# A four-block graph network on one core: the node update made inside the edge pass, query and key weights as one matrix, mean sums as fused passes

## The edit

- Edge pass: for each group it also loads the four node tiles of h and of x, makes h @ Wu + x + bu (transposes, copy, product, two adds) and stores it as the new x without the sum.
- The scores use one matrix, made once as Wq times the transpose of (Wk scaled by Wa and 128 ** -0.5): the product of f with ni times this matrix is summed over features by a column of ones. The key product and the scaled copy of q go; the product is now made right behind f, and the scores lag two groups in place of three.
- Score pass: it loads that x, adds the sum to it on VectorE and stores the total.
- Attention pass: it loads this total, and what is left is the layer norm, its transpose, the product with the GCN weights and one store.
- The two mean sums are `graph_pass` with a zero seed, scaled by 1/degree as they leave PSUM and stored in the row order of the other tables; `sum_over_nodes` and the scaling in `sage_pass` go. The planning of the steps drops or gains the small tables that this asks for.

```diff
 # steps of the kernel
-sum_over_nodes(k, t0, k.agg)
+graph_pass(k, t0, k.agg, k.mean_scale, own=False)
 sage_pass(k, t0, w["self0"], w["neigh0"], b["b0"], t1)
-sum_over_nodes(k, t1, k.agg)
+graph_pass(k, t1, k.agg, k.mean_scale, own=False)
 sage_pass(k, t1, w["self1"], w["neigh1"], b["b1"], t0, ins["x"], r0)
-edge_pass(k, t0)
-score_pass(k, k.elu_out)
-attention_pass(k, t0, k.elu_out, r0, r1, t1)
+edge_pass(k, t0, r0, r1)
+score_pass(k, r1, r0)
+attention_pass(k, r0, t1)
 ...
 # graph_pass, ScalarE
             def begin(lap, n):
-                r = n % RING
-                act.wait_ge(k.sp_dma[r].sem, k.sp_dma[r].at((lap * 2 + n // RING + 1) * (16 * loads)))
-                first = (n % 2) * GT
-                act.copy(k.ps[:, first:first + GT, 0:D], seed[:, r]).then_inc(seeded.sem, 1)
+                r, first = n % RING, (n % 2) * GT
+                if own:
+                    act.wait_ge(k.sp_dma[r].sem, k.sp_dma[r].at((lap * 2 + n // RING + 1) * (16 * loads)))
+                act.copy(k.ps[:, first:first + GT, 0:D], seed[:, r] if own else seed[:, :, :]
+                         ).then_inc(seeded.sem, 1)
 ...
 # sage_pass, ScalarE (and the transpose of TensorE reads ab in place of mean)
-            def means(t):
-                ...
-                for q in range(GT):
-                    ins = act.activation(mean[:, b, q, :], ab[:, t.r, q, :], ACT.Copy,
-                                         scale=k.mean_scale[:, bass.ds(t.g * GT + q, 1)])
 ...
 # score_pass, VectorE, after the one-hots of each half region of four steps
+                        at = bass.ds(need[3 + half], BLOCK)
+                        dve.wait_ge(added.sem, adds + (region * 2 + half))
+                        dve.tensor_tensor(total[:, at], sums[:, at], addend[:, at], ALU.add).then_inc(added.sem, 1)
 # score_pass, the SP queue
+            def load(lap, n):
+                r = n % RING
+                sp.wait_ge(finished.sem, finished.at(lap * UNROLL + (n - RING + 1)))
+                sp.dma_start(block_of(addend, r), rows(tiles, (lap * UNROLL + n) * GT, GT)
+                             ).then_inc(k.sp_dma[r].sem, 16)
 ...
 # attention_pass
-        loads = [(hb, h), (ab, agg), (xb, x)]
-            def first(t):
-                ...
-                act.copy(h_t[:, b], bank(k, b)).then_inc(s.in_copied.sem, 1)
-            def turn(t):
-                ...
-                    mm = pe.transpose(bank(k, b)[:, q, :], hb[:, t.r, q, :], k.ident[:, :])
-            def multiply(t):
-                ...
-                    mm = pe.matmul(bank(k, 4 + b)[:, q, :], h_t[:, b, q, :], k.w["u"][:, :],
-                                   start=True, stop=True)
-            def weigh(t):
-                ...
-                ins = dve.tensor_tensor(xb[:, t.r], ab[:, t.r], xb[:, t.r], ALU.add)
-            def bias(t):
-                ...
-                dve.tensor_tensor(yb[:, t.r], bank(k, 4 + t.b), k.b["u"][:, :, :], ALU.add
-            def total(t):
-                ...
-                dve.tensor_tensor(yb[:, t.r], yb[:, t.r], xb[:, t.r], ALU.add).then_inc(s.x_ready.sem, 1)
             def moments(t):
-                dve.wait_ge(s.x_ready.sem, t.done)
-                norm.moments(dve, yb, t)
+                dve.wait_ge(k.sp_dma[t.r].sem, t.landed(1))
+                norm.moments(dve, xb, t)
-        node_pass(k, loads, [(ob, out), (yb, x_out)], ...
+        node_pass(k, [(xb, x)], [(ob, out)], ...
 ...
 # edge_pass, the SP queue: besides the edge attributes and z
+                    for buf, of in ((node_h, h), (node_x, x)):
+                        sp.dma_start(buf[:, t.r], rows(of, t.g * GT, GT)).then_inc(k.sp_dma[t.r].sem, 16)
+                    sp.dma_start(rows(x_out, t.g * GT, GT), node_x[:, t.r]).then_inc(k.sp_second[t.r].sem, 16)
 # edge_pass, TensorE
+                def turn_nodes(t):
+                    pe.wait_ge(s.mm_read.sem, t.prior)
+                    for q in range(GT):
+                        mm = pe.transpose(bank(k, B_NODE)[:, q, :], node_h[:, t.r, q, :], k.ident[:, :])
+                    mm.then_inc(s.h_t.sem, 1)
+                def multiply_nodes(t):
+                    pe.wait_ge(s.h_copied.sem, t.done)
+                    for q in range(GT):
+                        mm = pe.matmul(bank(k, B_NODE)[:, q, :], node_t[:, q, :], k.w["u"][:, :], start=True,
+                                       stop=True)
+                    mm.then_inc(s.mm2_done.sem, 1)
 ...
-                    pe.wait_ge(s.q_ready.sem, t.prior)
-                    pe.matmul(ps[:, B_Q, :], k.w["q"][:, :], ni_t[:, t.r, :], start=True,
-                              stop=True).then_inc(s.h_t.sem, 1)
+                    pe.wait_ge(s.prod_ready.sem, t.prior)
+                    pe.matmul(ps[:, B_R, :], k.w_score[:, :], ni_t[:, t.b, :], start=True, stop=True)
 ...
-                    pe.matmul(ps[:, B_K, :], k.w["k"][:, :], f_t[:, t.r, :], start=True,
-                              stop=True).then_inc(s.k_ready.sem, 1)
-                by_groups(k, pe, (3, score), (2, key), (1, project), (0, turn))
+                by_groups(k, pe, (2, score), (1, multiply_nodes), (1, project), (0, turn), (0, turn_nodes))
 # edge_pass, ScalarE
-                    act.activation(q_t[:, t.b, :], ps[:, B_Q, :], ACT.Copy, scale=scale
+                    act.copy(node_t[:, :, :], bank(k, B_NODE)).then_inc(s.h_copied.sem, 1)
 ...
-                by_groups(k, act, (3, scores), (1, exponentials), (0, copy))
+                by_groups(k, act, (1, copy_nodes), (2, scores), (1, exponentials), (0, copy))
 # edge_pass, VectorE
-                    dve.tensor_tensor(prod[:, t.b, :], q_t[:, t.b, :], ps[:, B_K, :], ALU.mult
+                    dve.tensor_tensor(prod[:, t.b, :], f_t[:, t.r, :], ps[:, B_R, :], ALU.mult
+                def nodes(t):
+                    dve.wait_ge(s.mm2_done.sem, t.done)
+                    dve.tensor_tensor(node_x[:, t.r], bank(k, B_NODE), node_x[:, t.r], ALU.add
+                                      ).then_inc(s.mm_read.sem, 1)
+                    dve.wait_ge(s.mm_read.sem, t.done)
+                    dve.tensor_tensor(node_x[:, t.r], node_x[:, t.r], k.b["u"][:, :, :], ALU.add
+                                      ).then_inc(s.x_ready.sem, 1)
 ...
-                by_groups(k, dve, (3, masked), (2, product), (3, results), (1, features), (0, copy))
+                by_groups(k, dve, (3, results), (2, masked), (1, nodes), (1, features), (0, copy))
 ...
```

More of the change, by code:

```diff
@@ L29 @@
 RING = 7
-SPARE = 16
 HALF = 4
@@ L826, in plan_steps @@
         jk128 = sb("jk128", [P, STEPS])
-        row = sb("row", [1, 6, STEPS])
+        row = sb("row", [1, 2, STEPS])
         row_i = sb("row_i", [1, 3, STEPS], I32)
         ls_row = sb("ls_row", [1, 512])
-        trash_i = sb("trash_i", [1, STEPS], I32)
         tile_row = sb("tile_row", [1, 3, STEPS], I32)
@@ L925, in _ @@
                 c.mark(dve.tensor_tensor(jk[:, :], k_f[:, :], ik[:, :], ALU.subtract))
[L926 to L933, removed]
+                c.mark(dve.tensor_scalar(row[:, 1, :], ik[0:1, :], float(TILES - 1), None, ALU.min))
                 c.wait()
                 c.mark(dve.tensor_scalar(jk128[:, :], jk[:, :], float(P), None, ALU.mult))
-                dve.tensor_tensor(row[:, 3, :], jk[0:1, :], row[:, 2, :], ALU.subtract)
                 c.mark(dve.tensor_copy(row_i[:, 0, :], row[:, 1, :]))
@@ L980, in _ @@
                 c.wait()
[L982 to L1013, removed]
@@ new lines, in _ @@
+                new, slot = half_row[:, 0, :], half_row[:, 1, :]
+                part_i, turn_i = half_i[:, 0, :], half_i[:, 1, :]
+                dve.memset(new[:, 0:1], 0.0)
+                c.mark(dve.tensor_tensor(new[:, 1:], group[:, 1:], group[:, 0:halves - 1], ALU.not_equal))
+                c.mark(dve.tensor_scalar(part_i, group, float(RING - 2), None, ALU.add))
+                c.wait()
+                c.mark(dve.scalar_tensor_tensor(new, group, 2.0, new, ALU.is_ge, ALU.mult))
+                c.mark(dve.tensor_scalar(turn_i, part_i, float(-(-65536 // RING)), None, ALU.mult))
@@ new lines, in _ @@
+                c.wait()
+                c.mark(dve.tensor_scalar(turn_i, turn_i, 16, None, ALU.arith_shift_right))
+                c.wait()
+                c.mark(dve.scalar_tensor_tensor(slot, turn_i, -float(RING), part_i, ALU.mult, ALU.add))
+                c.wait()
+                c.mark(dve.scalar_tensor_tensor(slot, slot, -float(RING), new, ALU.add, ALU.mult))
+                c.wait()
+                for part_ in range(2):
+                    dve.tensor_scalar(k.ctl_need[o][:, :, 3 + part_], slot[:, part_::2], float(RING), float(GT * D),
+                                      ALU.add, ALU.mult)
@@ L1015, in _ @@
+                c.mark(dve.tensor_scalar(full_row[:, 0, 0:GROUPS - 2], k.ctl_last[o][:, 1:GROUPS - 1], 2, None,
+                                         ALU.arith_shift_right))
+                c.wait()
```

(133 more changed lines are left out.)

283 lines of the change are left out of this document (60 added, 223 removed).

## What the kernel has to compute

```python
h = relu(layernorm(x)); x = x + sage2layers(h)            # mean over in-edges, two layers
h = relu(layernorm(x)); x = x + attention(h)              # below
h = relu(layernorm(x)); x = x + gcn_elu_batchnorm_layernorm(h)
h = relu(layernorm(x)); x = x + three_gcn_layers(h)
# attention(h), 50000 nodes of 128, 50000 edges:
ni, nj = h[src], h[tgt]
mask = edge_attr[:, 0:1] < 8
f = elu(concat([ni, nj, ni - nj, edge_attr[:, :65]]) @ Wf + bf) * mask
a = tanh((ni @ Wq) * (f @ Wk) * 128 ** -0.5 @ Wa)
a_sum = segment_sum(a, src)
z = exp(a) / exp(a_sum)[src] * f
return (h + segment_sum(z, src)) @ Wu + bu
```

## The kernel as it stood

| | before |
|---|---|
| time, median of 3 (lowest to highest) | 7804.65 us (7804.23 to 7806.59) |
| profiled execution: its time, span | 7785.19 us, 7783.6 us |
| busy, share of the span: PE, DVE, ACT, POOL | 66%, 61%, 45%, 61% |
| mean granted TensorE clock | 0.8 |
| edge pass, gathers of ni and of nj on GpSimd: busy, idle before them, of it issue | 375.3 and 373.2 us, 118.1 and 119.5 us, 116.9 and 117.9 us |

### One profiled run, no edit

One profiled execution on the slowest core, in us unless ns is written; L12 is line 12 of the kernel. 1 busy time (PEld: TensorE's weight loads), 2 busy tenths in 40 slices (PEclk: granted clock), 3 DMA queues, 4 the chain that ended last, 5 costly groups with the idle time before them and its releaser, 6 DMA issues. The chain is left out here.

```text
span 7783.6 us, 161431 instructions
## 1 busy us (share of the span) xinstructions
PE 5113.3 (66%) x26904; PEld 3919.8 (50%) x26905; DVE 4743.0 (61%) x16746; ACT 3527.1 (45%) x9746; POOL 4732.5 (61%) x5243
## 2 busy tenths in 40 slices
PE   5777763668766676888886676567644466566565
PEld 2333322558755565555555566554133355555555
DVE  7888885775477785334333498345888644444444
ACT  2666650005500485222234476334577655555333
POOL 3777762772377324777751122775488777777777
PEclk9888876779978898889889899778755577777667
DMA  1222224558655895333334498456645444444566
GB/s 48 79 78 80 77 78 118 156 158 248 207 154 158 252 337 173 94 93 93 94 98 138 155 323 281 145 160 197 216 170 173 141 145 154 135 154 151 170 202 193
DMA packets 911456, 1220.96 MB, mean 157 GB/s; under 512 B 201617, under 2 KB 518612, under 8 KB 911334
## 3 DMA queue, kind: packets, MB, share of 16 engines
q1 hardware_dynamic: 597542, 699.95, 28.4%
q0 software_dynamic: 196288, 453.49, 19.1%
q10 hardware_dynamic: 117504, 66.35, 2.9%
HBM read 715.24 MB, written 504.56 MB: 157 GB/s over the span
## 5 line engine op out<-in xcount | busy, mean ns | idle before, releaser
L1338 POOL DMA_INDIRECT ring<-table,staged x1568 | 1557.0, 993 | 476.1 <-issue 400.9
L1414 PE MATMUL ps<-ring,hot 128*128 x6272 | 1244.1, 372 | 824.0 <-DVE hot L1377 616.8
L1414 PEld LDWEIGHTS ps<-ring,hot 128*128 128x128 f32 x6272 | 1120.6, 273 | 947.9 <-issue 945.5
L1377 DVE TENSOR_TENSOR hot<-iota,rel_dst 128x512 f32<-128x512 f32 x588 | 406.4, 691 | 826.4 <-POOLq L1318 651.3
L1114 POOL DMA_INDIRECT ring<-table,staged x784 | 749.9, 956 | 238.4 <-issue 198.8
L1173 PE MATMUL ps<-ring,hot 128*128 x3136 | 607.7, 362 | 433.4 <-POOLq L1094 299.6
L1173 PEld LDWEIGHTS ps<-ring,hot 128*128 128x128 f32 x3136 | 541.0, 258 | 500.4 <-issue 498.2
L1797 POOL DMA_DIRECT2D table<-out x294 | 158.8, 540 | 895.2 <-ACT out L2033 339.2
L1154 DVE SCALAR_TENSOR_TENSOR acc<-acc,keep_now,ps 128x128 f32<-128x128 f32 x1568 | 535.2, 341 | 238.0 <-PE ps L1173 230.2
L670 POOL DMA_INDIRECT rec_src<-staged_src,place x392 | 377.8, 964 | 231.1 <-issue 130.7
L1198 ACT COPY rel_now<-rel_dst 128x8 f32 (+1 forms) x200 | 39.5, 197 | 1020.3 <-DVE acc L1154 952.4
(11 more groups left out here) (407 smaller groups left out, 12947.1 us busy)
## 6 DMA issues: line engine op xcount, KB each, us to landing
seed<-table SPq DMA_DIRECT2D x392, 256.0 KB
h<-table SPq DMA_DIRECT2D x294, 256.0 KB
table<-out POOLq DMA_DIRECT2D x294, 256.0 KB
agg<-acc SPq DMA_DIRECT2D x784, 64.0 KB
agg<-acc ACTq DMA_DIRECT2D x784, 64.0 KB
agg<-agg SPq DMA_DIRECT2D x196, 256.0 KB
residual<-y POOLq DMA_DIRECT2D x196, 256.0 KB
x<-residual SPq DMA_DIRECT2D x196, 256.0 KB
```

Source lines behind the costliest of these rows:

```text
L1338: pool.indirect_dma_start(ring[:, q * D:(q + 1) * D], None, table, bass.IndirectOffsetOnAxis(ap=staged[:, b, q:q + 1], axis=0)).then_inc(k ...
L1377: ins = dve.tensor_tensor(hot[:, q:q + HALF, :], k.iota[:, :].unsqueeze(1).to_broadcast([P, HALF, P]), k.rel[o][:, bass.ds(step + q, HALF) ...
L1414: pe.matmul(flat[:, bass.ds(banks[q], D)], hot[:, region * REGION + q, :], ring[:, bass.ds(slots[q], D)], start=False, stop=True, skip_gro ...
```

## Measured

The edit saved 1.6% of the run time.

| | before | after |
|---|---|---|
| time, median (lowest to highest), 4 runs each on one chip | 7804.44 us (7801.33 to 7806.59) | 7681.89 us (7673.65 to 7686.89) |
| ratio, 95% interval | | 0.9842 (0.983 to 0.9854) |
| span of the profiled execution | 7783.6 us | 7685.3 us |

The change took 122.6 us off the time, and 98.3 us off the spans of the two profiled executions; the profiled execution of the kernel before, at 7785.19 us, was faster than its four timed runs. The table lays the spans out by pass, each from its first instruction in the trace to the first of the next pass.

What follows compares the result with a forecast made beforehand. It took DMA, then ScalarE, to bound the attention pass, GpSimd's gathers the sums and edge pass, TensorE the first SAGE pass. Terms -150 - 8 + 12 + 30 = -116 us took 7804.65 to about 7690 us, range 7635 to 7765.

Steps and rivals of the forecast that it cites:

- Attention pass: Attention pass: two of five transfers stay, VectorE loses three adds, ScalarE becomes longest at 2.41 us per group; 150 us less.
- Edge pass: Edge pass: TensorE, 9.95 us per group at most with four added transposes, just fits under the gathers; 12 us more.
- strongest other side: Edge: TensorE stalls at 11.4 us per group (+127 us); score adds in full (+135 us); near 7909 us; slower 0.06.
- The two sums: The two sums: paced by the gathers GpSimd issues, before and after; no change.
- Second SAGE pass: Second SAGE pass: ScalarE's mean work goes, but at DMA share 0.98 only the sums' row order helps; 8 us less.
- Score pass: Score pass: two adds of 0.687 us per group join VectorE, busy 1.42 of 4.07 us, mostly hidden; 30 us more.
- All else: First SAGE pass: TensorE sets it, no change; the remaining passes get no term in the sum.
- The fused sums as a whole: Two sums unchanged, first SAGE pass unchanged, second SAGE pass 8 us less through the sums' row order.

## Review

### Why the total was right, and which steps of the prediction were not

The measured outcome, 7804.44 to 7681.89 us, comes from the move of the node update out of the attention pass. That pass went from 423.7 to 244.3 us, and with the update put back, and the scores three groups behind as in the old kernel, the kernel took 7814.66 us, 1.0013 of the kernel before (1.0003 to 1.0023); with the update moved and the same lag it took 7647.69 us, 0.9809 (0.9794 to 0.9824). Of that gain the shorter lag of the scores gave back 34 us (7681.89 us against 7647.69), and the fused sums cost 13 us. The predicted 7690 us was 8 us off, and that was luck: the terms were wrong by up to 53 us one way and 29 us the other, and cancelled. By the profiled spans, on which the passes are compared, the change was 98 us where 116 were forecast.

- **Attention pass, predicted 150 us less: right in mechanism, undersized.** The step was that three of five transfers and three adds of VectorE leave, so that a group falls from 4.11 us to ScalarE's 2.41, 2.5 with stalls. ScalarE became the limit, but was busy 2.24 us per group (203.43 us in 91 groups) in 2.31 us: hardly any stall. The pass took 179.4 us less.
- **Edge pass, predicted 12 us more because TensorE's 9.95 us per group just fit under the gathers: failed.** It took 48.4 us more. The step set TensorE's busy time against a gather every 1.22 us, which counts the staging copies among the gathers: 752 gathers in 950 us are one every 1.26 us, 10.1 us a group. And busy time was not what failed: it stayed at 8.67 us per group (815.11 us in 950 before, 815.32 in 990 after, 94 groups each, at a granted clock of 0.88 and 0.95). What came on top was waiting in order: with the scores two groups behind in place of three, TensorE waits in every group for VectorE's product and for VectorE's z, which reads the PSUM that TensorE writes next, 174.6 us in 990, and GpSimd in turn waits for TensorE. With the scores three groups behind again, and the same work, the pass took 1029.7 us in place of 1062.6. Of the 15 us that stay, some 13 are slower gathers of nj (0.986 us against 0.952), which run beside the node adds. Without the node work the two-group lag was worse, 1134.7 us: TensorE waited 214.6 us in 1050, and the granted clock was 0.80. How much of that is the waits and how much the clock, no run parts. The prediction named the longer chain as its strongest other side, at 11.4 us per group; the chain came, at 10.5 us with the node work (94 groups in 990 us) and 11.4 us without (92 in 1050).
- **The two sums, predicted unchanged because gathers pace them before and after: failed.** Gathers did pace them, but the gathers themselves became slower, from 0.956 to 1.03 us on average, and the sums took 52.6 us more. Gathers that GpSimd started while VectorE made one-hots as a 128x512 operation on two SBUF inputs took 1.33 and 1.37 us in place of 0.95. With these one-hots made by 128x128 operations on one tensor and a column, 0.31 us each, the gathers went back to 0.959 us, the first sum from 541.8 to 515.6 us and the kernel to 7621.34 us. The Trainium skill, page "SBUF — State Buffer", section "Who interferes with whom", says that a VectorE instruction with two SBUF inputs contends with a GpSimd instruction that reads SBUF. The same section of the Trainium skill says that the order of issue decides which one blocks. This trace agrees, for gathers that take their list of rows from SBUF and start after VectorE's operation: the one that started 0.54 us before VectorE's end took 0.42 us longer, one in the edge pass that started 0.27 us before it 0.14 us longer. The kernel before had the difference already, in two of its later passes that sum in the fused way (first 6250 to 6700 us, one-hots of 128x512 from two tensors and adds of that size; then 4880 to 5350 us, one-hots of 128x128 by one-tensor operations, no adds):

```profile
L1338 POOL DMA_INDIRECT ring<-table,staged x342 | 343.5, 1004 | 102.5 <-issue 85.5 <-DMA ring<-table,staged 13.4 <-PE ps L1414 3.7
```

```profile
L1338 POOL DMA_INDIRECT ring<-table,staged x372 | 356.1, 957 | 111.5 <-issue 93.8 <-DMA ring<-table,staged 11.0 <-PE ps L1414 6.7
```

- **Second SAGE pass, predicted 8 us less by the row order of the sums: undersized.** It took 32.7 us less. The prediction gave the 8 us without a working. The DMA share was 0.98 before and 0.99 after, and the same five transfers per group moved at 359 GB/s in place of 329, which fits the row order. But ScalarE fell from 320.74 busy us in 360 to 215.48 in 330 in the same step, and as no run parted the two, the cause stays open.
- **Score pass, predicted 30 us more: oversized.** It took 8.5 us more, as the two adds per group (0.684 us each) went into VectorE's waits for TensorE, 191.9 us in the stretch before and 94.1 us after.
- **All else, predicted unchanged:** the first SAGE pass 7.0 us less, the rest 11.3 us more. No run was made for these.

The fused sums as a whole, which the prediction put at 8 us less (in the second SAGE pass), cost 13 us: alone on the kernel before they gave 7808.75 us against 7795.45, ratio 1.0017 (1.0008 to 1.0026). With the shorter one-hots the sums would keep their old time, and the 39.7 us that the two SAGE passes took less would be left as their gain; that is an estimate from the passes. Merging the query and key weights brought nothing that shows: with both and without the move the kernel took 1.0013 of the time before, as good as the fused sums alone.

### What to carry to other kernels

Work moved out of a pass that several engines and the DMA fill into one that a single queue paces can be nearly free, as long as every engine of the second pass still finds its inputs ready when its turn comes: here the edge pass took 1029.7 us with the node work and 1019.3 without, at equal lags. So compare not only busy times per group, but how many groups lie between a producer and its in-order consumer. When a pass is paced by gathers that GpSimd issues, look at what VectorE runs beside them: a long operation there whose tensors are all in SBUF can set the gathers' price. And a total that comes out right says little about the terms: set them against the trace pass by pass.

### What was not expected of the hardware

- One two-input SBUF operation of 0.69 us on VectorE held a gather for 0.42 us (0.95 to 1.37 us). In the lines of this document each held gather ends 0.82 or 0.83 us after VectorE's operation, whenever it started. An operation with one input in PSUM held none: in the edge pass of the kernel after, VectorE (first two lines) adds SBUF and SBUF from 3501.99 to 3502.68 us and works on PSUM and SBUF from 3505.88 to 3506.63 us. The gather that starts at 3502.41, within the first, takes 1.09 us; the one that starts at 3506.32, within the second and 0.31 us before its end, keeps its 0.95 us.

```profile
3501.99 0.69 DVE L2360 TENSOR_TENSOR node_x<-node_x,b_u 128x512 f32<-128x512 f32 x1
...
3505.88 0.75 DVE L2348 SCALAR_TENSOR_TENSOR f_t<-ps,b_f,m 128x512 f32<-128x512 f32 x1
```

```profile
3502.41 1.09 POOL L2226 DMA_INDIRECT nj<-table,staged_ij  x1 [0.30 <-issue]
...
3506.32 0.95 POOL L2226 DMA_INDIRECT nj<-table,staged_ij  x1 [0.30 <-issue]
```

- A one-input operation with its tensors in SBUF did it too. In the edge pass of the kernel before, VectorE runs one of 0.43 us, and the gather that starts within it takes 1.19 us and ends 0.83 us after it. So two inputs are not what it takes. The 128x128 one-hots that gave the sums their time back held gathers as well, but briefly, being 0.31 us long: in the first sum no gather took over 1.04 us, and the mean is 0.959 us.

```profile
3561.31 0.43 DVE L2538 TENSOR_SCALAR m<-ex 128x512 f32<-128x512 f32 x1 [2.94 <-ACT ex L2510]
```

```profile
3561.38 1.19 POOL L2425 DMA_INDIRECT ni<-table,staged_ij  x1 [0.30 <-issue]
```

- With the scores two groups behind, taking the node work away made a pass slower: the edge pass without its node loads, transposes, products and adds took 1134.7 us in place of 1062.6, at a granted clock of 0.80 in place of 0.95. With the scores three groups behind it did not (1019.3 us against 1029.7).
